# Cross attention on one core: high and low part of the transposed probabilities in one 448-column matmul

## What was changed

The two tiles of the transposed probabilities become one, with the high and the low part of each key tile next to each other, 224 + 224 columns. The product takes both in one matmul per key tile: 6 instead of 12, of 448 columns. Its bank then holds four blocks, of which three are summed: v high with both parts, and v low with the high part. ScalarE copies two blocks out instead of one, and VectorE makes two additions instead of one, with a semaphore between them. Before, the matmuls summed all four into two blocks; now the block of v low with the low part is computed and not used.

```diff
--- before.py
+++ after.py
@@ -608,18 +608,19 @@
         v = m.sb("v", [128, MT, NH, 2, DH], F32R)
         k = m.sb("k", [128, 4, KW], F32R)
         probs = m.sb("probs", [QT, 2, 2, MT * 128])
-        pT_hi, pT_lo = (m.sb(f"pT_{x}", [128, MT, S], F32R) for x in ("hi", "lo"))
+        pT = m.sb("pT", [128, MT, 2, S], F32R)
         stage_q = m.sb_under("stage_q", [128, CHUNK, FEAT])
         q_hi = m.sb("q_hi", [128, NH, S], F32R)
         q_raw = m.sb_under("q_raw", [128, NH, S])
         q_lo = m.sb("q_lo", [128, NH, S], F32R)
-        o_part = m.sb("o_part", [DH, S])
+        o_part = m.sb("o_part", [DH, 2, S])
+        o_sum = m.sb("o_sum", [DH, S])
         oT = m.sb("oT", [128, NH // 2, S])
         stat = m.sb("stat", [QT, NH, 2, 4])
         null_k = m.sb("null_k", [128, 4])
 
-        null_v = o_part[0:1, 0:DH]
-        null_row = pT_lo[0:1].rearrange("p t s -> p (t s)")[:, 0:NH * 2 * DH].rearrange("p (h i d) -> p h i d", h=NH, i=2)
+        null_v = o_part[0:1, 0, 0:DH]
+        null_row = pT[0:1].rearrange("p t i s -> p (t i s)")[:, 0:NH * 2 * DH].rearrange("p (h i d) -> p h i d", h=NH, i=2)
         ring = [m.bank(f"ring{n}") for n in range(RING)]
 
         s_bank = [m.bank(f"scores{j}", (128, 2, 512)) for j in range(2)]
@@ -638,7 +639,7 @@
         max_done = m.sem("max_done")
         max_ready, exp_done = m.sem("max_ready"), m.sem("exp_done")
         inverse_ready, probs_ready = m.sem("inverse_ready"), m.sem("probs_ready")
-        sum_steps = m.sem("sum_steps")
+        sum_steps, product_steps = m.sem("sum_steps"), m.sem("product_steps")
         oT_stored = m.sem("oT_stored")
         waits_alone = m.sem("waits_alone")
 
@@ -846,14 +847,14 @@
             def transposes(b, h):
                 for n in range(MT // 2):
                     act.wait_ge(ring_full, number(b, "transposes", h, n) + 1)
-                    act.copy(pT_hi[:, 2 * n:2 * n + 2, :].rearrange("p t s -> p (t s)"),
-                             bank("transposes", h, n)[:, 0:2 * S]).then_inc(ring_first, 1)
+                    act.copy(pT[:, 2 * n:2 * n + 2, 0, :],
+                             bank("transposes", h, n)[:, 0:2 * S].rearrange("p (t s) -> p t s", t=2)).then_inc(ring_first, 1)
 
             def product(b, h):
                 act.wait_ge(ring_full, number(b, "product", h) + 1)
 
                 act.wait_ge(ring_out, done(b, "product", h - 1) if h else done(b - 1, "product", NH - 1))
-                act.copy(o_part[:], bank("product", h)[0:DH, 0:S]).then_inc(ring_first, 1)
+                act.copy(o_part[:].rearrange("p i s -> p (i s)"), bank("product", h)[0:DH, 0:2 * S]).then_inc(ring_first, 1)
 
             def exponents(b, h):
                 for j in range(2):
@@ -956,14 +957,17 @@
             def transposes(b, h):
                 for n in range(MT // 2):
                     dve.wait_ge(ring_first, first(b, "transposes", h, n))
-                    part = (slice(None), slice(2 * n, 2 * n + 2), slice(None))
-                    dve.tensor_tensor(pT_lo[part].rearrange("p t s -> p (t s)"), bank("transposes", h, n)[:, 0:2 * S],
-                                      as_f32(pT_hi[part]).rearrange("p t s -> p (t s)"), ALU.subtract)\
+                    dve.tensor_tensor(pT[:, 2 * n:2 * n + 2, 1, :],
+                                      bank("transposes", h, n)[:, 0:2 * S].rearrange("p (t s) -> p t s", t=2),
+                                      as_f32(pT[:, 2 * n:2 * n + 2, 0, :]), ALU.subtract)\
                        .then_inc(ring_out, 1)
 
             def product(b, h):
                 dve.wait_ge(ring_first, first(b, "product", h))
-                dve.tensor_tensor(oT[(h % 2) * DH:(h % 2 + 1) * DH, h // 2, :], bank("product", h)[DH:128, 0:S], o_part[:],
+                dve.tensor_tensor(o_sum[:], bank("product", h)[DH:128, 0:S], o_part[:, 0, :], ALU.add)\
+                   .then_inc(product_steps, 1)
+                dve.wait_ge(product_steps, b * NH + h + 1)
+                dve.tensor_tensor(oT[(h % 2) * DH:(h % 2 + 1) * DH, h // 2, :], o_sum[:], o_part[:, 1, :],
                                   ALU.add).then_inc(ring_out, 1)
 
             def maxima(b, h):
@@ -1101,9 +1105,8 @@
                     pe.wait_ge(ring_out, done(b, "values", MT - 1))
                 for t in range(MT):
                     rows = 128 if t < MT - 1 else LAST + 1
-                    for n, p in enumerate((pT_hi, pT_lo)):
-                        last = pe.matmul(bank("product", h)[:, 0:S], v[0:rows, t, h].rearrange("p i d -> p (i d)"),
-                                         p[0:rows, t, :], start=(t == 0 and n == 0), stop=(t == MT - 1 and n == 1))
+                    last = pe.matmul(bank("product", h)[:, 0:2 * S], v[0:rows, t, h].rearrange("p i d -> p (i d)"),
+                                     pT[0:rows, t].rearrange("p i s -> p (i s)"), start=(t == 0), stop=(t == MT - 1))
                 last.then_inc(ring_full, 1)
 
             def body(b, more):
```

## The computation

```python
q = _split_heads(jnp.einsum('bnd,df->bnf', x, Wq))
kv = jnp.einsum('bmc,cf->bmf', context, Wkv)
k, v = jnp.split(kv, 2, axis=-1)
...
k = jnp.concatenate((nk, k), axis=-2)
v = jnp.concatenate((nv, v), axis=-2)
q = q * scale
sim = jnp.einsum('bhid,bhjd->bhij', q, k)
attn = jax.nn.softmax(sim, axis=-1)
out = jnp.einsum('bhij,bhjd->bhid', attn, v)
```

## The kernel as it stood

| | |
|---|---|
| time, median of 3 runs | 2814.96 us (2814.65 to 2815.78) |
| span of the profiled execution | 2817.8 us |
| that execution's own busy times | TensorE 2366.9 us (84%), VectorE 1662.6 us (59%), ScalarE 1026.6 us (36%), GpSimd 805.0 us (29%) |
| product matmuls (line 1105) | 2 x 768, 287 and 286 ns each |
| high parts by ScalarE, 128x448 (line 849) | 384, 540 ns each |
| low parts by VectorE, 128x448 (line 960) | 384, 619 ns each |
| copy of the product by ScalarE, 64x224 (line 856) | 0.34 us |
| addition by VectorE, 64x224 (line 966) | 0.39 us |

### One profiled run, no edit

One profiled execution on the slowest core, in us unless ns is written; L12 is line 12 of the kernel. 1 busy time (PEld: TensorE's weight loads), 2 busy tenths in 40 slices (PEclk: granted clock), 3 DMA queues, 4 the chain that ended last, 5 costly groups with the idle time before them and its releaser, 6 DMA issues. The chain is left out here.

```text
span 2817.8 us, 40713 instructions
## 1 busy us (share of the span) xinstructions
PE 2366.9 (84%) x13639; PEld 2105.5 (75%) x13639; DVE 1662.6 (59%) x2831; ACT 1026.6 (36%) x1932; POOL 805.0 (29%) x725
## 2 busy tenths in 40 slices
PE   7999599999999999599999999999878177777770
PEld 6999498888898898588888988988856055555550
DVE  4444454664664564545645745744666378888885
ACT  2111143443453453424534533533421044444431
POOL 0000221221221221212211211211222466666664
PEclk9999799999999999799999999999988589899885
DMA  4333502101201200222112012011053734432217
GB/s 141 108 120 108 170 1 64 59 13 54 63 22 41 63 24 7 90 67 64 24 39 63 24 39 63 24 39 31 7 168 89 228 128 137 134 113 100 75 60 216
DMA packets 119937, 217.04 MB, mean 77 GB/s; under 512 B 15541, under 2 KB 56613, under 8 KB 118853
## 3 DMA queue, kind: packets, MB, share of 16 engines
q1 hardware_dynamic: 107284, 178.90, 20.5%
q10 hardware_dynamic: 7472, 22.68, 2.0%
q0 software_dynamic: 5120, 14.68, 1.7%
HBM read 215.01 MB, written 55.74 MB: 96 GB/s over the span
## 5 line engine op out<-in xcount | busy, mean ns | idle before, releaser
L799 POOL TENSOR_SCALAR xa_probs<-xa_probs,xa_stat 112x752 f32<-112x752 f32 x256 | 227.8, 894 | 1211.7 <-DVE xa_stat L985 1211.7
L89 PE MATMUL xa_ring<-xa_ctx_hi,xa_wk_hi 128*128 128x376 f32 x1024 | 351.9, 344 | 65.0 <-POOL xa_ctx_lo L787 48.9
L90 PE MATMUL xa_ring<-xa_ctx_lo,xa_wk_hi 128*128 128x376 f32 x1024 | 348.7, 341 | 0.0
L91 PE MATMUL xa_ring<-xa_ctx_hi,xa_wk_lo 128*128 128x376 f32 x1024 | 347.7, 340 | 0.0
L944 DVE TENSOR_TENSOR xa_v<-xa_ring,xa_v 128x512 fp32r<-128x512 f32 x96 | 66.4, 692 | 453.4 <-ACT xa_v L836 443.3
L89 PE MATMUL xa_ring<-xa_wv_hi,xa_ctx_hi 128*128 128x512 f32 (+1 forms) x768 | 306.5, 399 | 4.4 <-DVE xa_k L952 3.4
L90 PE MATMUL xa_ring<-xa_wv_lo,xa_ctx_hi 128*128 128x512 f32 (+1 forms) x768 | 303.0, 395 | 0.0
L91 PE MATMUL xa_ring<-xa_wv_hi,xa_ctx_lo 128*128 128x512 f32 (+1 forms) x768 | 302.5, 394 | 0.0
L861 ACT ACTIVATE xa_probs<-xa_scores,xa_stat 112x752 f32<-112x752 f32 x256 | 227.2, 888 | 205.9 <-DVE xa_stat L975 199.2
L89 PEld LDWEIGHTS xa_ring<-xa_ctx_hi,xa_wk_hi 128*128 128x128 f32 x1024 | 198.5, 194 | 72.1 <-issue 49.3
L972 DVE TENSOR_REDUCE xa_stat<-xa_scores 112x1 f32<-112x752 f32 x256 | 238.6, 932 | 0.5
(11 more groups left out here) (253 smaller groups left out, 5530.0 us busy)
## 6 DMA issues: line engine op xcount, KB each, us to landing
ex_w_raw<-in_L_ffn_W_dram SPq DMA_DIRECT2D x86, 1024.0 KB
xa_raw<-in_ctxT_dram SPq DMA_DIRECT2D x62, 750.0 KB, 6.0
xa_q_raw<-qT_scratch SPq DMA_DIRECT2D x32, 448.0 KB, 6.3
slot_x_scratch<-sa_zeros ACTq DMA_DIRECT2D x8, 1376.0 KB, 4.8
ex_x<-slot_x_scratch SPq DMA_DIRECT2D x43, 256.0 KB, 2.6
slot_y_scratch<-ex_y ACTq DMA_DIRECT2D x43, 256.0 KB, 2.0
qT_scratch<-sa_xq SPq DMA_DIRECT2D x8, 896.0 KB, 4.2
oT_scratch<-xa_oT SPq DMA_DIRECT2D x16, 448.0 KB, 3.1
```

The source lines that it names most:

```text
L89: pe.matmul(out, stat_hi, mov_hi, start=first, stop=False)
L90: pe.matmul(out, stat_hi, mov_lo, start=False, stop=False)
L91: return pe.matmul(out, stat_lo, mov_hi, start=False, stop=last)
L799: pool.tensor_scalar(probs[:, h % 2, j, 0:KW], probs[:, h % 2, j, 0:KW], stat[:, h, j, 3:4], 1.0, ALU.mult, ALU.mult).then_inc(probs_ready, 1)
```

## Timing with the edit

Change in run time: +2.8%.

The changed kernel takes 2890.94 us (2890.35 to 2901.28) against 2814.81 us: a ratio of 1.028 (95% interval 1.0264 to 1.0295), 76 us slower. The forecast was 2819 us, 2808 to 2829.

A forecast was written before the change was run, and what follows sets the result against it. TensorE was taken to bound a batch's middle; 0.8 us saved against 0.9 us added per batch gave about 2 us over 14 batches, plus about 1 us in each half's last batch: +4 us, 2819 us (2808 to 2829).

The forecast's parts named there:

- a second addition of about 0.39 us and a step on a semaphore, some 0.43 us: On VectorE, per product: the added work, claimed hidden where keys lie between, but not for heads 6 and 7.
- VectorE's gapless chain: Low parts, maxima, context split, addition, low parts between TensorE's waits of 0.20 and 2.14 us before heads 4 and 5's products.
- Its term for that chain: Additions for heads 3 and 4 in VectorE's chain: 0.9 us added per batch, savings of products 4 and 5 lost.
- 0.13 was estimated: TensorE's product, six matmuls of 448 columns at 0.20 us: 0.13 us saved each, at most 16 us in 128 products.
- the +4 us of the forecast: Whole kernel: about 2 us over 14 batches, plus about 1 us more in the last batch of each half.
- The delay by head 4's second addition: In VectorE's chain, up to the last split the next batch's keys need: some 0.43 us, within 0.9 us per batch.
- The rival of a faster kernel: Added steps fit VectorE's gaps, all savings but the waits' share kept, 12 us: 2803 us; faster by over 0.2%: 0.17.
- The risk that was named: On TensorE after a longer wait: a matmul takes 0.56 instead of 0.27 us, possibly for longer; risk leans upward.

## Looking back

### Why the prediction was wrong

**The main cause.** The kernel became 76 us slower because VectorE's new second addition reads both inputs from SBUF while GpSimd runs a chain of instructions that read SBUF. At head 3 it then takes 4.53 us instead of 0.38 us, in each of the 14 batches that have a next one (7 of 8 in each half), right where TensorE waits for VectorE. With one operand of that addition read from PSUM, all else unchanged, the kernel took 2821.26 us beside 2819.11 us for the kernel before; with such an addition inside SBUF put into the kernel before, and nothing else of the change, it took 2908.56 us. With one of GpSimd's three instructions left out there, the same addition took 0.59 us. (These instructions read and write SBUF; the runs do not separate the two.) In the profiles of the changed kernel and of the one with the PSUM operand, the distance between the copies of the products of heads 3 and 4 is 10.21 us against 6.07 us, 4.14 x 14 = 58 us. Two batches in which head 5's addition met the same fate were 3.5 and 3.7 us longer than the others. That makes 65 of the 69 us between the spans, 2888.6 and 2819.5 us.

**The step that failed.** The forecast of 2819 us gave VectorE "a second addition of about 0.39 us and a step on a semaphore, some 0.43 us". It took the price from the existing addition, which has the same size but reads one input from PSUM. The duration was right for 98 of 128 additions (0.38 us); what was left out is where the operands lie and what GpSimd does at that moment. The forecast put the additions of heads 3 and 4 rightly into VectorE's gapless chain, which TensorE waits for, but looked at TensorE, VectorE and ScalarE only. Its term for that chain was 0.9 us per batch; the wait of head 4's product alone grew by 4.6 us, from 0.20 to 4.80 us.

The Trainium skill, "SBUF — State Buffer", section "Who interferes with whom", says that a VectorE instruction with two SBUF inputs contends with a GpSimd instruction that reads SBUF, and that one with at most one SBUF input, outside VectorE's two-port modes, does not. With that rule these traces agree: 4.53 us with two SBUF inputs, 0.38 us with one, both begun 0.54 us after the start of a GpSimd instruction. The same page of the Trainium skill says in its section "Summary: rules for kernel authors" that the second to issue blocks until the first finishes. At head 5 that is what twelve of 14 batches show, where the addition took 0.6 us and ended 0.24 us behind GpSimd's first instruction. At head 3 the wait went past that in all 14 batches: the first GpSimd instruction ended at about 1073.56 us (1072.67 + 0.89, what one normalisation takes) and the addition at 1077.74 us, behind all three. The measurement decides: reckon with up to the whole run of instructions that GpSimd has back to back.

**It could be seen before.** The kernel before has another instruction of VectorE with both inputs in SBUF, near the same place: the subtraction that gives the low part of a piece of the next batch's context. VectorE does three such pieces, of one size. The first takes 2.08 us, the two others 3.35 us together, about 1.7 us each:

```profile
1045.05 2.08 DVE L935 TENSOR_TENSOR xa_ctx_lo<-xa_raw,xa_ctx_hi 128x1500 fp32r<-128x1500 f32 x1
...
1051.87 3.35 DVE L935 TENSOR_TENSOR xa_ctx_lo<-xa_raw,xa_ctx_hi 128x1500 fp32r<-128x1500 f32 x2
```

The first began at 1045.05 us, while GpSimd, in the same kernel, ran until 1045.54 us:

```profile
1040.69 1.77 POOL L799 TENSOR_SCALAR xa_probs<-xa_probs,xa_stat 112x752 f32<-112x752 f32 x2
1042.42 3.12 POOL L787 TENSOR_TENSOR xa_ctx_lo<-xa_raw,xa_ctx_hi 128x1500 fp32r<-128x1500 f32 x1
```

The new addition was to stand behind head 3's old one, which ended at 1041.1 us (1040.74 + 0.39): 4.4 us ahead of the end of that run.

**What was right in kind.** The merged product saves 0.11 us (1.33 to 1.22 us), where 0.13 was estimated; with the second addition left out the kernel took 2809.72 us, 0.24% below the kernel before. The length of the added chain by itself costs about what was forecast: with the PSUM operand the kernel took 11.5 us more than without the second addition, and ended 2 us above the kernel before (ratio 1.0009, interval 0.9999 to 1.0019, so perhaps nothing), against the +4 us of the forecast. That this sum came so near is in part luck, since one of its terms stood in the wrong place.

**Two terms of that sum that were off.** The delay by head 4's second addition, 0.43 us in the forecast, did not show: with the PSUM operand the products of heads 4 and 5 are 6.22 us apart, where they were 6.27 us. The context piece ahead of that addition started later, met only the last 0.17 us of GpSimd's run and took 1.75 us instead of 2.08 us. In exchange the forecast left out the end of a batch: TensorE's last transposes now wait 0.69 us for the bank of head 6's product, and the distance of the last two products grew from 8.40 to 8.89 us.

**The rival of a faster kernel.** The strongest way to the other side, 2803 us if the added steps fit into gaps of VectorE, did not happen: even without the second addition the time was 2809.72 us.

**The risk that was named.** The forecast feared that a longer wait would make TensorE's matmuls slower. Behind the 4.80 us wait the granted clock, the third number from the end of the line, was 0.50 of full speed, the 1.2 GHz level:

```profile
1079.50:1082.10 2.60, 2.59 (x8) 2.23 (x8) 2.53 (x5) 1.52 (x3) 0.00 (x0) 0.50 0.61 235
```

With the PSUM operand it stayed at 1.00 at the same place, the 2.4 GHz level, behind a wait of 0.66 us:

```profile
1046.00:1048.60 2.60, 2.53 (x19) 2.40 (x20) 2.53 (x6) 1.54 (x4) 2.22 (x1) 1.00 0.00 0
```

The six matmuls of head 4's product took 2.61 us, against 1.49 us there. It cost little: from head 4's product to head 6's the changed kernel needs at most 0.12 us more than the one with the PSUM operand, in the twelve batches where head 5's addition is not long.

### What to carry to other kernels

When a VectorE instruction is added, price it by its operands' memories as well as by its size, and look at what GpSimd runs at that moment. Of two tensors to be added, leave one in PSUM if it is there anyway (here that alone turned 1.028 into 1.0009). Where a small instruction with a constant shape has a maximum of ten times its median (here 4527 against 384 ns), look for the other engine whose instruction ends just before it does. Removing one such meeting can create the next (with GpSimd's subtraction for the context left out, the addition fell from 4.53 to 0.59 us at head 3 and rose from 0.6 to 3.1 us at head 5). So take the cause away at every place before judging: with the PSUM operand at head 3 alone the kernel still took 2870.13 us, with it at heads 3 and 5 2823.98 us.

### What the runs showed of the hardware that was not expected

In the last batch of each half, the changed kernel's second addition at head 5, with both inputs in SBUF, meets one GpSimd instruction alone and takes 0.87 us. It ends 0.24 us behind that instruction, at 1195.13 and 1194.89 us in the first half:

```profile
1194.26 0.87 DVE L970 TENSOR_TENSOR xa_oT<-xa_o_sum,xa_o_part 64x224 f32<-64x224 f32 x1
```

```profile
1194.00 0.89 POOL L800 TENSOR_SCALAR xa_probs<-xa_probs,xa_stat 112x752 f32<-112x752 f32 x1 [0.40 <-DVE xa_stat L989]
```

An addition that meets a run of GpSimd instructions may be let in after the first of them or only after the last. With the same three instructions in GpSimd's queue (two normalisations and the rounding of the queries) the changed kernel's addition at head 5 took 0.6 us in twelve batches and 3.1 us in two; with the PSUM operand at head 3 alone it took 3.1 us in all 14. What decides it was not found. Where VectorE got in, GpSimd's pair of normalisations took 1.89 instead of 1.77 us.
